# A router whose padded weights stay in the array: streamed tokens, a copy and two small transposes in a one-core graph layer

## The chip, the cores and the metric

The kernel runs on one NeuronCore of a Trainium2 chip. The metric is the device time of one execution in microseconds (us); several runs are taken and their median is compared. The engines are named as in the profile: PE is TensorE (PEld its weight loads), DVE is VectorE, ACT is ScalarE, POOL is GpSimd, SP is SyncE.

## What is computed

A layer over 6250 nodes with 256 features: layer norm, a sum over 106250 edges with a two-layer perceptron, a linear attention over all nodes, a residual, a second layer norm, and a mixture of 8 experts of which each node uses the best two. The change touches only the router of that last part:

```python
logits = tokens @ router_w.T                      # 6250 x 256 times 256 x 8
probs = softmax(logits)
rw, re = top_k(probs, 2); rw = rw / max(rw.sum(), 1e-12)
combine = zeros(N, 8).at[arange(N)[:, None], re].set(rw)
out = tokens
for e in range(8):
    out = out + combine[:, e:e+1] * (gelu(tokens @ w1[e] + b1[e]) @ w2[e] + b2[e])
```

`x` then becomes `x + out`, which is the result.

## The kernel before, in words

The nodes are cut into 49 tiles of 128 rows (the last has 106), and two tiles make a step: 25 steps, 0 to 24, the last with one tile. A first part normalises all nodes, writes a 16-bit table of them to device memory, and accumulates the attention's key-value matrix. The main loop (`main_program`, line 358) then goes through the steps, and every engine runs the same hand-written list `ORDER` (line 342), from which it takes its own part of each key. A key belongs to a step shifted by `AHEAD` (line 354): the edge sums ("hot", "agg", "h") are made two steps ahead, the attention and the router ("g") for the step itself, the experts ("m": "l1", "gelu", "l2", "add", numbered 0 to 7) one step behind. So while step 22's router runs, the experts 5 to 7 of step 21 stand beside it. Where the text says step 22 it means the pass of the list with the router of step 22. The numbers of the kernel before are used for all lines.

POOL gathers the table rows of each tile's edges: 18 indirect DMAs for each tile (line 624), into a ring of two halves. A gather into a half waits for the edge sum of the tile that used it last (line 649). PE's edge sum "agg 1 0" waits for the second tile's rows (line 1081).

The router (PE, lines 1061 to 1075) waits for the split, transposed tokens `tokT` and for each of the two tiles issues six products (`PASSES`, line 64: high times high, high times low and low times high, each over two halves of the 256 features). The tokens are the stationary side, 128 columns, and the router weights `wr` the moving side, 8 columns:

```python
last = pe.matmul(ps_g[1][0:r, t * NE:(t + 1) * NE], tokT[:, v, ap, k, t * P:t * P + r],
                 wr[:, wp, k, :], start=n == 0, stop=n == len(PASSES) * KH - 1,
                 skip_group_check=True)
```

The logits land as rows of nodes with 8 columns. On DVE the key "weigh" (lines 1465 to 1503) waits for them (`c_lg`), takes the 8 largest values in order (MAX8, line 1470), their indices, and the negated maximum (line 1475). ACT then makes the exponentials with their sums (line 845), for which it changes its function table and, for the next "gelu", changes it back. DVE goes on with reciprocals, the two weights and `comb`.

In `ORDER` the router is followed by "weigh", "l2 5", "l1 7", "add 5", "agg 1 1", "l2 6", "agg 1 2", "gelu 7", "add 6", "h 1", "l2 7", "add 7". Each engine keeps to this order. On PE "l2 7" (line 987) waits for the high part of gelu 7 from ACT (line 777), for its low part from DVE (lines 1385 and 1386, in the rows L1351), and for "add 5" from DVE (line 991). On DVE "weigh" and "add 5" stand ahead of the low part of gelu 7; on ACT the exponentials stand ahead of gelu 7 (line 771). The high part for "l2 5" is gelu 5's, for "l2 6" gelu 6's.

`stage_w` (line 131) holds weights on their way in, and is not used in the main loop.

Of the kernel before, what the change touches and what calls it, by code (L numbers as in the profile page):

```python
# [106 lines left out]
def gps_layer(nc, x_d, src_d, dst_d, w, out_d):  # L107
    with ExitStack() as ctx:
# [20 lines left out]
        wr = sb("wr", [P, 2, KH, NE], F32R)  # L129
# [114 lines left out]
        combT = sb("combT", [NE, 2 * P])  # L244
# [55 lines left out]
        c_tk, c_khi, c_klo = count("tokT_in_psum", 1), count("tokT_hi", 1), count("tokT_lo", 1)  # L300
        c_lg, c_top, c_et, c_comb = count("logits", 1), count("top_logits", 1), count("top_exp", 1), count("combine_weights", 1)
# [28 lines left out]
        def halves(b):  # L330
# [20 lines left out]
                       "out", "ln2", "tok", "tokT", "toksplit", "router", "weigh"),  # L351
# [231 lines left out]
        def _(pool):  # L583
# [4 lines left out]
            pool.memset(ones[:, :], 1.0).then_inc(s_const, 1)  # L588
            pool.iota(tile_base[:, :], [[P, TILES]], base=0, channel_multiplier=0,
# [11 lines left out]
            pool.wait_ge(s_const, 8)  # L601
            pool.affine_select(out=ident[:, :], in_=ident[:, :], compare_op=ALU.not_equal, fill=1.0, base=0,
                               pattern=[[-1, P]], channel_multiplier=1).then_inc(s_const, 1)
            for b in range(P // HD):

                pool.wait_ge(s_const, 9 + b)
                pool.memset(headmask[b * HD:(b + 1) * HD, b * HD:(b + 1) * HD], 1.0).then_inc(s_const, 1)
            pool.wait_ge(s_const, 9 + P // HD)
# [50 lines left out]
        def _(act):  # L659
# [63 lines left out]
            act.activation(wr[:, 0], wr_f[:, :, :], ACT.Copy).then_inc(s_wrs, 1)  # L723
# [23 lines left out]
            def stage(key, s, arg, v):  # L747
# [89 lines left out]
                elif key == "toksplit":  # L837
# [3 lines left out]
                    act.activation(tokens(tokT[:, v, 0], s), tokens(halves(ps_g[0]), s), ACT.Copy).then_inc(c_khi.sem, 1)  # L841
                elif key == "weigh":
# [27 lines left out]
        def _(pe):  # L870
            pe.wait_ge(s_const, 9 + P // HD)
# [106 lines left out]
            def stage(key, s, arg, v):  # L978
# [82 lines left out]
                elif key == "router":  # L1061
# [3 lines left out]
                    c_qs.wait(pe, s, 1)  # L1065
                    r = rows(s)
                    for t in range(tiles_of(s)):
                        n = 0
                        for wp, ap in PASSES:
                            for k in range(KH):  # L1070
                                last = pe.matmul(ps_g[1][0:r, t * NE:(t + 1) * NE], tokT[:, v, ap, k, t * P:t * P + r],  # L1071
                                                 wr[:, wp, k, :], start=n == 0, stop=n == len(PASSES) * KH - 1,
                                                 skip_group_check=True)
                                n += 1
# [487 lines left out]
```

## Time and profile before

| | |
|---|---|
| median of three runs | 1414.3 us (1411.83, 1414.3, 1414.6) |
| the profiled execution | 1412.54 us, span 1410.6 us |
| mean granted TensorE clock | 0.952 of full speed |
| PE busy | 1209.1 us, 86% |
| DVE, ACT busy | 962.5 us, 706.0 us |
| POOL busy | 914.2 us, 65% |
| shares of the chain that ended last | POOL 51%, issue 20%, PE 17%, DVE 6% |

The span reaches from the first to the last instruction; 1.9 us of the execution's time lie around it. "Issue" is time in which an engine waited for nothing that the profile shows; on POOL it is the 0.30 us between two gathers. Starts are in us from the span's beginning. In a timeline row the second number is the time that the instructions lasted together, and the brackets at the end give the engine's idle time before them and what ended it. Matmuls overlap, so the time from one group to the next is read from their starts.

### The profile page before, as it was taken

To read this page: it belongs to the slowest core of one execution; us is meant where nothing else is said; L and a number is where in the kernel's file an instruction comes from. 1 tells how busy PE (TensorE), PEld (TensorE's weight loads), DVE (VectorE), ACT (ScalarE), POOL (GpSimd) and SP (SyncE) were. 2 spreads that over 40 slices of the span, in tenths; PEclk is the share of its full clock that TensorE was granted. 3 is DMA by queue.
4 is the path that set the end of the run, shared out by engine and by line. 5 is a ranking of instruction groups with operands and counts; after the bars stand their busy time and mean duration, and the time that the engine had idled before them with its cause. 6 is when DMAs were issued, how large, how long until landed. Compare 5 with 4: busy or idle time off the path is not lost.

```text
span 1410.6 us, 26929 instructions
## 1 busy us (share of the span) xinstructions
PE 1209.1 (86%) x8447; PEld 1047.5 (74%) x8447; DVE 962.5 (68%) x2658; ACT 706.0 (50%) x1413; POOL 914.2 (65%) x916
## 2 busy tenths in 40 slices
PE   0048997869989988898989989989899899899997
PEld 0036776658878877787879878878788788788887
DVE  7957655656767767765876767758757677677664
ACT  4654443435635553555455535545555455455554
POOL 1247775477777777777777777777777777772000
PEclk9999998989989999998999989989989899899999
DMA  9875553234444444444444444444444344441000
GB/s 278 280 237 162 162 151 111 77 108 130 124 117 121 131 125 114 121 129 118 122 120 133 123 110 126 130 117 124 120 127 128 108 130 129 116 121 59 19 12 12
DMA packets 116953, 175.65 MB, mean 125 GB/s; under 512 B 32219, under 2 KB 88371, under 8 KB 116914
## 3 DMA queue, kind: packets, MB, share of 16 engines
q0 software_dynamic: 42400, 115.71, 28.8%
q10 hardware_dynamic: 35964, 33.61, 7.8%
q1 hardware_dynamic: 38550, 25.85, 6.1%
q8 instruction: 20, 0.33, 0.1%
q14 instruction: 19, 0.16, 0.0%
HBM read 155.89 MB, written 19.20 MB: 124 GB/s over the span
## 4 chain that ended last, share of the span: by engine, by line
POOL 51%; issue 20%; PE 17%; DVE 6%; DMA 3%; ACT 2%; SPq 0%; POOLq 0%; DVEq 0%; ACTq 0%
POOL ring L624 51%; PE bank L948 4%; PE bank L961 3%; PE bank L915 3%; PE bank L878 3%; DMA area<-xn_scratch 1%; DMA ring<-table_scratch,idx_stage 1%; DMA area<-in_x 1%; DVE ring L1253 1%; PE bank L925 1%; PE bank L903 1%; DVE lstat L1234 1%; PE bank L1071 1%; ACT wkv L777 0%; DVE area L1392 0%
## 5 line engine op out<-in xcount | busy, mean ns | idle before, releaser
L624 POOL DMA_INDIRECT ring<-table_scratch,idx_stage x882 | 891.8, 1011 | 300.6 <-issue 267.2
L961 PE MATMUL bank<-we,wkv 128*128 128x256 f32 (+1 forms) x2352 | 344.2, 297 | 6.5 <-DVE wkv L1351 3.8
L961 PEld LDWEIGHTS bank<-we,wkv 128*128 128x128 f32 (+1 forms) x2352 | 310.7, 196 | 21.2 <-ACT wkv L777 6.1
L948 PE MATMUL bank<-tokT,we 128*128 128x256 f32 (+1 forms) x2400 | 322.4, 286 | 0.0
L948 PEld LDWEIGHTS bank<-tokT,we 128*128 128x128 f32 x2400 | 301.5, 193 | 0.0
L878 PE MATMUL bank<-ring,onehot 128*128 128x512 f16 x882 | 230.7, 403 | 72.2 <-DMA ring<-table_scratch,idx_stage 60.9
L1351 DVE TENSOR_TENSOR wkv<-area,wkv 128x512 fp32r<-128x512 f32 (+1 forms) x200 | 135.8, 679 | 163.3 <-ACT wkv L777 163.3
L771 ACT ACTIVATE area<-bank,be 128x256 f32<-128x256 f32 (+1 forms) x400 | 165.1, 464 | 77.8 <-PE bank L948 77.2
L878 PEld LDWEIGHTS bank<-ring,onehot 128*128 128x128 f16 x882 | 78.5, 101 | 161.4 <-DVE onehot L1280 48.9
L1392 DVE SCALAR_TENSOR_TENSOR area<-bank,comb,area 128x256 f32<-128x256 f32 (+1 forms) x392 | 169.2, 472 | 17.1 <-PE bank L961 16.9
L1280 DVE TENSOR_TENSOR onehot<-iota_h,dst_rel 128x768 f16<-128x768 f16 x147 | 137.6, 953 | 3.5
L777 ACT ACTIVATE wkv<-area 128x512 fp32r<-128x512 f32 (+1 forms) x200 | 124.6, 623 | 21.6 <-PE bank L961 15.9
L835 ACT ACTIVATE area<-area,gnm,gy 128x256 f32<-128x256 f32 (+1 forms) x49 | 26.9, 595 | 198.4 <-DVE gnm L1458 198.4
L915 PE MATMUL bank<-wkv,xT 128*128 128x512 f32 (+1 forms) x294 | 84.0, 423 | 0.5 <-ACT xT L731 0.5
L903 PE MATMUL bank<-ident,area 128*128 128x128 f32 (+1 forms) x98 | 21.0, 302 | 69.8 <-DMA area<-xn_scratch 68.5
L845 ACT ACTIVATE etop<-top,ntop 128x8 f32<-128x8 f32 (+1 forms) x49 | 14.4, 294 | 129.8 <-DVE ntop L1475 129.8
L903 PEld LDWEIGHTS bank<-ident,area 128*128 128x128 f32 (+1 forms) x98 | 12.1, 150 | 75.2 <-POOL we L613 60.2
L974 PE MATMUL bank<-ident,area 128*128 128x128 f32 (+1 forms) x392 | 57.6, 279 | 7.1 <-ACT area L835 3.5
L771 ACT ACT_TABLE_LOAD x49 | 62.9, 1283 | 0.9
L793 ACT ACTIVATE xT<-bank 128x512 fp32r<-128x512 f32 (+1 forms) x25 | 14.7, 587 | 94.3 <-PE bank L974 94.3
L915 PEld LDWEIGHTS bank<-wkv,xT 128*128 128x128 f32 (+1 forms) x294 | 53.7, 196 | 10.4 <-ACT xT L731 0.8
L1071 PEld LDWEIGHTS bank<-wr,tokT 128*128 128x128 f32 (+1 forms) x294 | 49.5, 249 | 9.0 <-issue 4.4
(153 smaller groups left out, 1548.1 us busy)
## 6 DMA issues: line engine op xcount, KB each, us to landing
ring<-table_scratch,idx_stage POOLq DMA_INDIRECT x882
area<-xn_scratch ACTq DMA_DIRECT2D x48, 256.0 KB
area<-in_x SPq DMA_DIRECT2D x12, 512.0 KB, 7.0
table_scratch<-ring SPq DMA_DIRECT2D x6, 1024.0 KB, 7.3
area<-xn_scratch ACTq DMA_DIRECT2D x48, 128.0 KB, 2.3
area<-in_x ACTq DMA_DIRECT2D x24, 256.0 KB
out<-area ACTq DMA_DIRECT2D x24, 256.0 KB
xn_scratch<-area SPq DMA_DIRECT2D x3, 1024.0 KB
```

The lines of the kernel that those rows point to most:

```text
L624: pool.indirect_dma_start(out=ring[:, u, j, :].bitcast(F32), out_offset=None, in_=table_d.bitcast(F32), in_offset=bass.IndirectOffsetOnAxi ...
L771: last = act.activation(tokens(gact[:, i % 2], s)[:, half], tokens(halves(ps_l1[i % 2]), s)[:, half], ACT.Gelu, bias=be1[:, i, half:half + 1])
L777: act.activation(tokens(gT[:, i % 2, 0], s), tokens(gact[:, i % 2], s), ACT.Copy).then_inc(c_ghi.sem, 1)
L878: return pe.matmul(ps_agg[:, :], onehot[:, u, j, :], ring[:, u, j, :], start=j == 0, stop=j == J - 1)
L915: last = pe.matmul(ps_kvp[u][0:r, :], mxT[:, u, ap, k, 0:r], wkv[:, wp, k, :], start=n == 0, stop=n == len(PASSES) * KH - 1)
L948: last = pe.matmul(tokens(halves(bank_), s)[:, half], weight[:, wp, k, half * P:(half + 1) * P], tokens(act_parts[:, ap], s)[:, k], start= ...
L961: last = pe.matmul(halves(bank_)[0:r, t, :], act_parts[:, ap, k, t * P:t * P + r], weight[:, wp, k, :], start=n == 0, stop=n == len(pairs) ...
L974: last = pe.transpose(halves(bank_)[:, k, t * P:t * P + r], src[0:r, t, k * P:(k + 1) * P], ident[0:r, 0:r])
L1071: last = pe.matmul(ps_g[1][0:r, t * NE:(t + 1) * NE], tokT[:, v, ap, k, t * P:t * P + r], wr[:, wp, k, :], start=n == 0, stop=n == len(PAS ...
L1280: return dve.tensor_tensor(onehot[:, u, c:c + n], iota_h[:, :].rearrange("p (o c) -> p o c", o=1).broadcast_to([P, n, P]), dst_rel[:, u, c ...
L1351: return dve.tensor_tensor(tokens(parts_[:, 1], s), tokens(whole, s), tokens(parts_[:, 0], s).bitcast(F32), ALU.subtract)
L1392: last = dve.scalar_tensor_tensor(out=acc[0:r, v, t, :], in0=halves(ps_l2[i % 2])[0:r, t, :], scalar=comb[0:r, v, t, i:i + 1], in1=acc[0:r ...
```

## The change

The router weights are padded with zeros to 128 columns and become the stationary side, and both tiles' tokens, 256 columns, the moving side: 6 matmuls instead of 12. The logits then stand transposed, 8 rows by 256 columns, in `ps_g[1]`. ACT copies them to `logT` ("lgcopy"), and PE turns them back with one transpose for each tile into another place of `ps_g[1]` ("lgback"), from where "weigh" reads. `logT` and `combT` are now views of `stage_w`. In the list, "lgcopy" follows the router, and "lgback" and "weigh" follow "l2 5".

```diff
-        wr = sb("wr", [P, 2, KH, NE], F32R)
+        wr = sb("wr", [P, 2, KH, P], F32R)
...
-        combT = sb("combT", [NE, 2 * P])
+        combT, logT = stage_w[0:NE, 0, 0, :], stage_w[0:NE, 0, 1, :]
...
-                 "hot 1 1", "hot 1 2", "gelu 6", "agg 1 0", "router", "weigh", "l2 5", "l1 7", "add 5", "agg 1 1",
+                 "hot 1 1", "hot 1 2", "gelu 6", "agg 1 0", "router", "lgcopy", "l2 5", "lgback", "weigh", "l1 7", "add 5", "agg 1 1",
...
+            pool.memset(wr[:, :, :, :].bitcast(F32), 0.0).then_inc(s_const, 1)
...
-            act.activation(wr[:, 0], wr_f[:, :, :], ACT.Copy).then_inc(s_wrs, 1)
+            act.wait_ge(s_const, 10 + P // HD)
+            act.activation(wr[:, 0, :, 0:NE], wr_f[:, :, :], ACT.Copy).then_inc(s_wrs, 1)
...
+                elif key == "lgcopy":
+                    c_lgT.wait(act, s, 1)
+                    c_lg.wait(act, s, 0)
+                    n = SUPER * P if tiles_of(s) == SUPER else LAST_ROWS
+                    act.activation(logT[:, 0:n], ps_g[1][0:NE, 0:n], ACT.Copy).then_inc(c_lgc.sem, 1)
...
+                    n = 0
+                    for wp, ap in PASSES:
+                        for k in range(KH):
+                            last = pe.matmul(tokens(halves(ps_g[1]), s)[:, 0], wr[:, wp, k, :], tokens(tokT[:, v, ap], s)[:, k],
+                                             start=n == 0, stop=n == len(PASSES) * KH - 1, skip_group_check=True)
+                            n += 1
+                    last.then_inc(c_lgT.sem, 1)
+                elif key == "lgback":
+                    c_lgc.wait(pe, s, 1)
+                    pe.sem_inc(s_gate, 1)
                     r = rows(s)
                     for t in range(tiles_of(s)):
-                        n = 0
-                        for wp, ap in PASSES:
-                            for k in range(KH):
-                                last = pe.matmul(ps_g[1][0:r, t * NE:(t + 1) * NE], tokT[:, v, ap, k, t * P:t * P + r],
-                                                 wr[:, wp, k, :], start=n == 0, stop=n == len(PASSES) * KH - 1,
-                                                 skip_group_check=True)
-                                n += 1
+                        last = pe.transpose(ps_g[1][0:r, 2 * P + t * NE:2 * P + (t + 1) * NE], logT[:, t * P:t * P + r],
+                                            ident[0:NE, 0:NE])
                     last.then_inc(c_lg.sem, 1)
...
-                        inc(dve.max(top[0:r, t, :], ps_g[1][0:r, t * NE:(t + 1) * NE]))
+                        inc(dve.max(top[0:r, t, :], ps_g[1][0:r, 2 * P + t * NE:2 * P + (t + 1) * NE]))
```

The other lines of the diff count one more constant in `s_const`, write the low part of `wr` into its first 8 columns (line 1269), read the logits at their new place (line 1474) and name the new keys.

On PE, in step 22, the stretch from the router to "l2 7" (the last two rows) stood so before:

```order
L1071 MATMUL bank<-wr,tokT 128x8 [waits q_normed,tokT_lo,tokT_hi]
L1071 MATMUL bank<-wr,tokT 128x8 x11
L961 MATMUL bank<-we,wkv 128x256 [waits expert_added,gelu_lo,gelu_hi]
L961 MATMUL bank<-we,wkv 128x256 x11
L948 MATMUL bank<-tokT,we 128x256 [waits gelu]
L948 MATMUL bank<-tokT,we 128x256 x11
L961 MATMUL bank<-we,wkv 128x256 [waits expert_added,gelu_lo,gelu_hi]
L961 MATMUL bank<-we,wkv 128x256 x11
L961 MATMUL bank<-we,wkv 128x256 [waits expert_added,gelu_lo,gelu_hi]
L961 MATMUL bank<-we,wkv 128x256 x11
```

The same stretch of PE in step 22 stands so now (lines of the changed kernel; 1077 is the router, 1086 the transposes of "lgback", 969 and 956 the experts' "l2" and "l1"):

```order
L1077 MATMUL bank<-tokT,wr 128x256 [waits q_normed,tokT_lo,tokT_hi]
L1077 MATMUL bank<-tokT,wr 128x256 x5
L969 MATMUL bank<-we,wkv 128x256 [waits expert_added,gelu_lo,gelu_hi]
L969 MATMUL bank<-we,wkv 128x256 x11
L1086 MATMUL bank<-ident,stage_w 128x8 [waits logitsT_copied]
L1086 MATMUL bank<-ident,stage_w 128x8
L956 MATMUL bank<-tokT,we 128x256 [waits gelu]
L956 MATMUL bank<-tokT,we 128x256 x11
L969 MATMUL bank<-we,wkv 128x256 [waits expert_added,gelu_lo,gelu_hi]
L969 MATMUL bank<-we,wkv 128x256 x11
L969 MATMUL bank<-we,wkv 128x256 [waits expert_added,gelu_lo,gelu_hi]
L969 MATMUL bank<-we,wkv 128x256 x11
```

The router has half its matmuls, and the instruction that gives DVE its logits now stands behind "l2 5". In steps up to 21, "agg 1 1" and "agg 1 2" stand on either side of "l2 6" in both kernels.

On ACT, in step 22, from gelu 6's last part to gelu 7, it was:

```order
L777 ACTIVATE wkv<-area 128x512 [waits expert_l2,gelu]
L845 ACT_TABLE_LOAD
L845 ACTIVATE etop,esum<-top,ntop 128x8 [waits top_logits]
L845 ACTIVATE etop,esum<-top,ntop 128x8
L771 ACT_TABLE_LOAD [waits gelu_lo]
L771 ACTIVATE area<-bank,be 128x256 [waits expert_l1]
```

And on ACT in the same place it is now:

```order
L780 ACTIVATE wkv<-area 128x512 [waits expert_l2,gelu]
L849 ACTIVATE stage_w<-bank 8x256 [waits logits,logitsT]
L853 ACT_TABLE_LOAD
L853 ACTIVATE etop,esum<-top,ntop 128x8 [waits top_logits]
L853 ACTIVATE etop,esum<-top,ntop 128x8
L774 ACT_TABLE_LOAD [waits gelu_lo]
L774 ACTIVATE area<-bank,be 128x256 [waits expert_l1]
```

The copy of the logits stands ahead of the table load for the exponential, and waits for the router. DVE and SP keep their order; POOL has one instruction more, the memset.

## Rows read from the trace of the kernel before

**Rows 1.** POOL's groups by line, 240 us to 1410 us: count, busy us, mean ns, idle before.

```profile
L624 POOL DMA_INDIRECT ring<-table_scratch,idx_stage x774 | 784.7, 1014 | 260.2 <-issue 234.6 <-PE bank L878 25.6
```

**Rows 2.** Waits of PE, whole span: us in total, times, longest us.

```profile
PE bank L878 <- DMA ring<-table_scratch,idx_stage: 60.9, 18, 5.2
```

**Rows 3.** Timeline of PE, step 21: "agg 1 0", the router's neighbour, and "l2 7".

```profile
1259.53 1.47 PE L878 MATMUL bank<-ring,onehot 128*128 128x512 f16 x6 [1.28 <-DMA ring<-table_scratch,idx_stage]
...
1268.88 1.78 PE L961 MATMUL bank<-we,wkv 128*128 128x256 f32 x12
```

**Rows 4.** Timeline of PE, step 22: router, "l2 5", "l1 7", "l2 6", "l2 7".

```profile
1302.86 1.47 PE L1071 MATMUL bank<-wr,tokT 128*128 128x8 f32 x12 [1.11 <-ACT tokT L841]
1304.19 1.68 PE L961 MATMUL bank<-we,wkv 128*128 128x256 f32 x12
1305.71 1.58 PE L948 MATMUL bank<-tokT,we 128*128 128x256 f32 x12
1307.12 1.60 PE L961 MATMUL bank<-we,wkv 128*128 128x256 f32 x12
1310.18 1.67 PE L961 MATMUL bank<-we,wkv 128*128 128x256 f32 x12 [1.46 <-DVE wkv L1351]
```

**Rows 5.** Timeline of DVE, step 22: first of "weigh", and gelu 7's low part.

```profile
1304.65 0.24 DVE L1470 MAX8 top<-bank 128x8 f32<-128x8 f32 x2
...
1309.40 0.68 DVE L1351 TENSOR_TENSOR wkv<-area,wkv 128x512 fp32r<-128x512 f32 x1
```

**Rows 6.** Timeline of ACT, step 22: gelu 7's high part.

```profile
1308.60 0.63 ACT L777 ACTIVATE wkv<-area 128x512 fp32r<-128x512 f32 x1
```

**Rows 7.** Timeline of POOL: the first work after its constants.

```profile
21.49 2.91 POOL L613 TENSOR_TENSOR wkv<-stage_w,wkv 128x512 fp32r<-128x512 f32 x2 [18.33 <-ACT wkv L682]
```

**Rows 8.** Timeline of ACT, step 23: the copy of `combT`, 8 rows by 256.

```profile
1315.59 0.35 ACT L785 ACTIVATE combT<-bank 8x256 f32<-8x256 f32 x1
```

**Rows 9.** Timeline of DVE, step 21: first of "weigh", and gelu 7's low part.

```profile
1262.90 0.24 DVE L1470 MAX8 top<-bank 128x8 f32<-128x8 f32 x2
...
1267.45 0.68 DVE L1351 TENSOR_TENSOR wkv<-area,wkv 128x512 fp32r<-128x512 f32 x1
```

**Rows 10.** Timeline of PE, step 23: router, "l2 5", "l2 6", "l2 7".

```profile
1342.18 1.47 PE L1071 MATMUL bank<-wr,tokT 128*128 128x8 f32 x12 [0.90 <-ACT tokT L841]
1343.51 2.75 PE L961 MATMUL bank<-we,wkv 128*128 128x256 f32 x12
...
1347.95 1.59 PE L961 MATMUL bank<-we,wkv 128*128 128x256 f32 x12
1350.48 1.67 PE L961 MATMUL bank<-we,wkv 128*128 128x256 f32 x12 [0.94 <-ACT wkv L777]
```

**Rows 11.** Stretches of PE: window, its length, PE busy, PEclk (granted share), DMA share, GB/s.

```profile
252.00:256.00 4.00, 3.92 (x19) 0.64 0.25 70
264.00:268.00 4.00, 4.00 (x27) 1.00 0.34 98
...
1344.00:1346.00 2.00, 2.00 (x11) 0.50 0.03 8
```

**Rows 12.** Timeline of PE, step 24 (one tile): router and "l2 7".

```profile
1378.37 0.69 PE L1071 MATMUL bank<-wr,tokT 128*106 128x8 f32 x6 [0.56 <-issue]
...
1384.70 1.66 PE L961 MATMUL bank<-we,wkv 128*128 128x256 f32 x12 [1.25 <-DVE wkv L1351]
```

**Rows 13.** Timeline of ACT, step 24: table load and exponential.

```profile
1379.37 1.28 ACT L845 ACT_TABLE_LOAD   x1
1380.67 0.30 ACT L845 ACTIVATE etop<-top,ntop 106x8 f32<-106x8 f32 x1
```

**Rows 14.** Timeline of DVE, step 24: first of "weigh".

```profile
1380.00 0.17 DVE L1470 MAX8 top<-bank 106x8 f32<-106x8 f32 x1
```

**Rows 15.** Timeline of PE, first step of the main loop: two work groups after waits.

```profile
250.74 0.66 PE L974 MATMUL bank<-ident,area 128*128 128x128 f32 x4 [2.04 <-ACT area L824]
...
262.18 0.84 PE L974 MATMUL bank<-ident,area 128*128 128x128 f32 x4 [2.15 <-ACT area L835]
```

More of the change, by code:

```diff
@@ L300, in gps_layer @@
         c_tk, c_khi, c_klo = count("tokT_in_psum", 1), count("tokT_hi", 1), count("tokT_lo", 1)
+        c_lgT, c_lgc = count("logitsT", 1), count("logitsT_copied", 1)
         c_lg, c_top, c_et, c_comb = count("logits", 1), count("top_logits", 1), count("top_exp", 1), count("combine_weights", 1)
@@ L350, in gps_layer @@
                  "g": ("trans", "split", "q", "qexp", "gin1", "relu", "norm", "recip", "spread", "norm2", "qsplit",
-                       "out", "ln2", "tok", "tokT", "toksplit", "router", "weigh"),
+                       "out", "ln2", "tok", "tokT", "toksplit", "router", "lgcopy", "lgback", "weigh"),
                  "m": ("combT", "combcopy", "bias2", "accbias", "l1", "gelu", "l2", "add", "store")}
@@ L600, in _ @@
                       allow_small_or_imprecise_dtypes=True).then_inc(s_const, 1)
-            pool.wait_ge(s_const, 8)
+            pool.wait_ge(s_const, 9)
             pool.affine_select(out=ident[:, :], in_=ident[:, :], compare_op=ALU.not_equal, fill=1.0, base=0,
@@ L604, in _ @@
             for b in range(P // HD):
-                pool.wait_ge(s_const, 9 + b)
+                pool.wait_ge(s_const, 10 + b)
                 pool.memset(headmask[b * HD:(b + 1) * HD, b * HD:(b + 1) * HD], 1.0).then_inc(s_const, 1)
-            pool.wait_ge(s_const, 9 + P // HD)
+            pool.wait_ge(s_const, 10 + P // HD)
             for n in range(EARLY_W):
@@ L870, in _ @@
         def _(pe):
-            pe.wait_ge(s_const, 9 + P // HD)
+            pe.wait_ge(s_const, 10 + P // HD)
             pe.wait_ge(s_ctlchain, 2)
@@ L1175, in control_chunks @@
                 dve.wait_ge(s_dst, 48)
-                dve.wait_ge(s_const, 9 + P // HD)
+                dve.wait_ge(s_const, 10 + P // HD)
                 dve.tensor_tensor(d_bad, d_next, d_cur, ALU.is_lt).then_inc(s_ctlchain, 1)
@@ L1268, in _ @@
             dve.wait_ge(s_wrs, 1)
-            dve.tensor_tensor(wr[:, 1], wr_f[:, :, :], wr[:, 0].bitcast(F32), ALU.subtract).then_inc(s_wrs, 1)
+            dve.tensor_tensor(wr[:, 1, :, 0:NE], wr_f[:, :, :], wr[:, 0, :, 0:NE].bitcast(F32), ALU.subtract).then_inc(s_wrs, 1)
             def relative(u, tile):
@@ L1473, in stage @@
                     for t in range(nt):
-                        inc(dve.max_index(topi[0:r, t, :], top[0:r, t, :], ps_g[1][0:r, t * NE:(t + 1) * NE]))
+                        inc(dve.max_index(topi[0:r, t, :], top[0:r, t, :], ps_g[1][0:r, 2 * P + t * NE:2 * P + (t + 1) * NE]))
                     dve.tensor_scalar(ntop[0:r, 0:nt], top[0:r, 0:nt, 0], -1.0, None, ALU.mult).then_inc(c_top.sem, 1)
```

## The prediction

> **What bounds the kernel now.** I read the chain of waits first: POOL's gathers hold half of it, so the second view is POOL's own group. From 240 us on, 774 gathers keep POOL busy for 784.7 us and cost 234.6 us of issue; only 25.6 us of its idle time are put down to PE [rows 1]. That is 1019 us for 43 tiles, 23.7 us for a tile and 47.4 us for a step, with nothing between the gathers that PE could shorten. The third view is the list of PE's waits: 18 times it stood waiting for gathered rows, 60.9 us in all and at most 5.2 us [rows 2]. So in the loop PE is the follower, and what it saves in a step it waits longer for the next gather. The last of these waits is 1.28 us before 1259.53, in step 21 [rows 3]. Behind it PE has all its rows in time, and the remaining 151 us are a chain on PE, DVE and ACT. The change can only be felt there, in the routers of steps 21, 22, 23 and 24.
>
> The fourth view is the timeline of that tail. What the reader is to see in it: after each router PE runs "l2 5", "l1 7" and "l2 6" and then stands before "l2 7", 1.46 us in step 22, waiting for DVE [rows 4]. DVE is late because the chain of small operations of "weigh" and "add 5" lies between MAX8 and gelu 7's low part: 1304.65 to 1309.40, 4.75 us [rows 5]. ACT's part is done at 1309.23 [rows 6], just before. So "l2 7", and with it the whole next step, is timed by when MAX8 may begin, not by PE.
>
> **The change, part by part.**
>
> Edits outside the router. The memset of `wr` comes in POOL's first microseconds, ahead of 18.33 us of waiting [rows 7]; the zeros are awaited later, by one small copy on ACT. `combT` and `logT` in `stage_w` cost no instruction. No DMA is added. All at nothing; without that cover the memset would cost under 1 us, by an estimate from the 1.45 us that POOL needs for a subtraction of the same 512 columns (two in 2.91 us) [rows 7].
>
> The router on PE. Twelve matmuls took 1302.86 to 1304.19, 1.33 us [rows 4]. Six with 256 columns: twelve of "l1 7" take 1305.71 to 1307.12, 1.41 us, so six take 0.71 [rows 4]. Saved: 0.6.
>
> The two transposes. Before, no matmul has 8 stationary rows and 8 moving columns. Bounds: nothing, if they hide in their neighbours, and 0.38 us, twice the 0.11 of the old router's matmuls (1.33 / 12) [rows 4] with a tail of 0.15. I take 0.2 us of PE, and 0.35 us from their start until DVE sees the logits. PE's own balance is then -0.4 us for a step.
>
> The copy on ACT is new: 0.35 us, as for the equal shape of `combT` [rows 8]. It starts when the router ends, while "l2 5" keeps PE for 1.52 us [rows 4], and is done a microsecond before PE wants it. Only step 0 has no "l2 5" between; there PE would wait about 0.5 us for the copy, early in the loop, where it follows POOL anyway. Behind the copy on ACT stand the table load and the exponentials, which wait for MAX8 anyway.
>
> The new place of "weigh" is the costly part. Let R be the start of the router. Before, MAX8 began at R + 1.79 in step 22, straight behind earlier DVE work [rows 4, 5]. Now the logits come at R + 0.71 (router) + 1.52 ("l2 5") + 0.35 = R + 2.58, and with a hand-over R + 2.65: 0.85 us later. What queues behind it on DVE is the rest of "weigh", "add 5", and the low part of gelu 7, for which "l2 7" waits; on ACT the exponentials and gelu 7. Nothing else hides it.
>
> - Step 21: MAX8 from 1262.90 to about 1263.3, and the low part of gelu 7 from 1267.45 [rows 9] to 1267.9, ready for PE at 1268.6. "l2 7" began at 1268.88 [rows 3], because the edge sums stand between. It comes about 0.25 earlier: **-0.25**.
> - Step 22: "l2 7" was at R + 7.32 and comes at R + 8.17: **+0.85**.
> - Step 23: it was at R + 8.30 [rows 10], because PE ran at 0.50 of its clock by 1344 [rows 11], behind a wait of 0.90 us and the old router, so that "l2 5" and "l1 7" took 4.44 us in place of 2.93 [rows 4, 10]. With the new router's longer matmuls I expect that stretch at the full clock, so R + 8.17: **-0.1**. With the low clock kept it is +0.45.
> - Step 24, one tile: MAX8 was at R + 1.63 and "l2 7" at R + 6.33 [rows 12, 14]. Six matmuls of 106 columns lie between 0.55 and 0.71; with 0.64, "l2 5" and one transpose MAX8 comes at R + 2.5: **+0.85**. The table load of 1.28 us moves behind a copy of at most 0.35, from R + 1.0 to R + 1.35, and ends at R + 2.6, before the exponential is due, 0.67 behind MAX8 as before, at R + 3.15 [rows 13, 14].
>
> In the row of step 24 the exponential begins 0.02 us after the load's end [rows 13]. The Trainium skill (ScalarE: Activation LUTs, What ACT_TABLE_LOAD costs) adds a drain of about 1.38 us to each load; by that the exponential of step 24 would wait until R + 4.0, and the sum would be 0.85 higher. The trace disagrees with it here, and the row decides.
>
> The sum of the four is +1.35 us with the clock high. After the last "l2 7" all that follows stands behind it on PE, so it carries to the end.
>
> The clock is the term that is least sure. PE's wait before "l2 7" grows: "l2 6" ends 0.4 earlier and "l2 7" comes 0.85 later, so 1.46 becomes 2.7 us in steps 22 and 23, and about 2 in step 24. After 1.46 us the clock stayed high. After a wait of 2.04 us PE ran at 0.64 in the next stretch, after one of 2.15 it kept 1.00 [rows 11, 15]. A low stretch costs 4.44 - 2.93 = 1.5 us [rows 4, 10], between 2.4 and 1.2 GHz. With waits above both of these I count one low stretch for the two steps: **+1.5**. Ends: none, and three (+4.5).
>
> The Trainium skill (TensorE: Matmul & The Clock Gate, Part 1) has it that the low clock is the default and that activity lifts it; by that a longer gap before "l2 7" is a cost in each step. The rows speak half for it, so it is the second rival below.
>
> Against the profiled execution's own 1412.54 us the forecast is 1412.54 + 1.35 + 1.5 = 1415.4. That execution was a quick one: the four times known are 1411.83, 1412.54, 1414.3 and 1414.6, mean 1413.3. I lay the sum on this mean: 1413.3 + 2.85 = **1416.2 us**, 1.9 above the median of 1414.3, which is 0.13%. A measurement of this kernel can tell about 0.2%, 2.8 us, from no change.
>
> **The rivals.**
>
> 1. The clock stays high in all three waits. For it: 2.15 us without a drop. Against it: 2.04 us with one. 1413.3 + 1.35 = 1414.7.
> 2. Slower: the longer wait before "l2 7" drops the clock in each of steps 22 and 23, perhaps 24 too. The place is the stretch after "l2 7", where PE has no gap that would take the loss; the price is 1.5 us each; it decides from a wait somewhere above 2 us, of which the rows show both outcomes. 1413.3 + 1.35 + 3.0 = 1417.7, with three 1419.2.
> 3. DVE's delay is hidden, and only PE's saving counts: -0.4 in three steps, nothing in step 24, and step 23's "l2 7" back at R + 7.3, a microsecond earlier. 1413.3 - 2.2 = 1411.1. For it: step 21, where the edge sums cover. Against it: in steps 22 and 24 "l2 7" waits for DVE's row already [rows 4, 12].
> 4. The change pays in every step, because PE is 86% busy and paces the loop: 24 times -0.4 is -9.6, so 1403.7. Against it: POOL's gathers without a gap and PE's 18 waits [rows 1, 2].
>
> **How the numbers follow.** Forecast 0.45, rival 1 0.18, rival 2 0.28, rival 3 0.06, rival 4 0.02, and 0.01 for what I don't see. Slower by over 0.2% means above 1417.1: rival 2, and a quarter of the forecast, since runs alone differ by 2.8 us: 0.39. Faster means below 1411.5: most of rival 3 and rival 4: 0.06. Within: 0.55. The range leaves out rivals 3 and 4 and the end of rival 2, and takes in rival 1 with a quick set of runs: 1413.0 to 1419.2. With both signs small and no change likeliest, the forecast's own range is 1414.8 to 1417.6.
>
> **What would show it.** In the changed kernel's profile: POOL's row of 774 gathers as it is, and PE's waits for gathered rows a few tenths longer. The router as 6 matmuls in 0.7 us, no low clock beside it. "l2 5" before two transposes of some 0.2 us. MAX8 idle before it, waiting for PE's transposes, some 0.8 us in step 22. "l2 7" waiting about 2.7 us in steps 22 and 23, and after one of them a stretch with PEclk 0.5. I am wrong if MAX8 comes no later after the router than 1.8 us, if "l2 7" waits no longer than 1.5, or if the tail from the last gather wait to the end, 151 us, gets shorter.

## The result, and the profile after

The changed kernel took 1424.7 us (median of 1423.8, 1424.71 and 1427.62): 1.0076 times the kernel before, with an interval of 1.0039 to 1.0113. Run again beside 20 runs of the kernel before it took 1423.97 us against 1412.81: 1.0082, interval 1.0061 to 1.0103. The forecast was 1416.2 with a range up to 1419.2: the side was right, the size was not. The profiled execution took 1423.8 us, span 1422.0, against 1410.6 before.

First PE's timeline in step 22, the counterpart of [rows 4]: router, "l2 5", the two transposes, "l1 7", "l2 6", "l2 7".

```profile
1306.53 0.95 PE L1077 MATMUL bank<-tokT,wr 128*128 128x256 f32 x6 [1.11 <-ACT tokT L844]
1307.33 1.59 PE L969 MATMUL bank<-we,wkv 128*128 128x256 f32 x12
1308.85 0.28 PE L1086 MATMUL bank<-ident,stage_w 8*128 8x8 f32 x2
1309.06 1.70 PE L956 MATMUL bank<-tokT,we 128*128 128x256 f32 x12
1310.61 1.59 PE L969 MATMUL bank<-we,wkv 128*128 128x256 f32 x12
1314.82 1.67 PE L969 MATMUL bank<-we,wkv 128*128 128x256 f32 x12 [2.62 <-DVE wkv L1364]
```

This is what the prediction had drawn: a router of 0.80 us, two transposes of 0.21 behind "l2 5", and "l2 7" at R + 8.29 after a wait of 2.62 us for DVE. DVE's timeline of the same step says why: MAX8 stands idle for PE's transposes, and begins at R + 2.76.

```profile
1309.29 0.25 DVE L1483 MAX8 top<-bank 128x8 f32<-128x8 f32 x2 [0.88 <-PE bank L1086]
...
1314.04 0.68 DVE L1364 TENSOR_TENSOR wkv<-area,wkv 128x512 fp32r<-128x512 f32 x1
```

The groups of the page and the list of PE's waits answer to the copy's duration [rows 8] and to PE's waits [rows 2]: the copy takes 0.37 us, MAX8 waits 101.5 us in all for the transposes, and the waits for gathered rows grew from 60.9 to 77.2 us. POOL's 774 gathers from 240 us on took 783.8 us, against 784.7 [rows 1].

```profile
L1483 DVE MAX8 top<-bank 128x8 f32<-128x8 f32 (+1 forms) x49 | 6.1, 165 | 101.5 <-PE bank L1086 101.5
L849 ACT ACTIVATE stage_w<-bank 8x256 f32<-8x256 f32 (+1 forms) x25 | 9.2, 368 | 126.6 <-PE bank L1077 126.6
```

```profile
PE bank L886 <- DMA ring<-table_scratch,idx_stage: 77.2, 21, 5.1
```

Where the 11.4 us between the two spans lie is read from a few starts that both traces have (before: [rows 3, 4, 10, 12]; R is the router's start; the last "l2 7" of the changed kernel is shown below the table, at 1390.25):

| stretch | before | after | difference |
|---|---|---|---|
| start to "agg 1 0" of step 21 | 1259.53 | 1261.67 | +2.14 |
| to R of step 22 | 43.33 | 44.86 | +1.53 |
| to R of step 23 | 39.32 | 40.36 | +1.04 |
| to R of step 24 | 36.19 | 36.03 | -0.16 |
| to "l2 7" of step 24 | 6.33 | 7.33 | +1.00 |
| to the end | 25.90 | 31.75 | **+5.85** |

The first two rows are not the change's. Of the kernel before there are five more traces below that are the same up to the router of step 22 (before_wide, gap24, gap24_long, before_fill, before_shift), and there "agg 1 0" of step 21 starts between 1259.52 and 1266.30 and R of step 22 comes 44.66 to 48.10 us behind it; in the changed kernel's own two traces the numbers are 1261.67 and 44.86, 1257.20 and 44.96. The trace before was the quickest of its kind in this stretch. This is PE in before_wide, with a longer wait for the gather than the changed kernel's 3.86:

```profile
1261.23 2.74 PE L878 MATMUL bank<-ring,onehot 128*128 128x512 f16 x6 [5.03 <-DMA ring<-table_scratch,idx_stage]
```

What is the change's lies behind R of step 22: 107.7 us to the end of the span before, 115.5 and 118.5 in the two traces of the changed kernel.

Half of the 11.4 us lies behind the last "l2 7", in a pass that the change does not touch: the experts of the last tile, 106 rows. This is PE's timeline there, after:

```profile
1390.25 1.67 PE L969 MATMUL bank<-we,wkv 128*128 128x256 f32 x12 [1.78 <-DVE wkv L1364]
1391.76 1.44 PE L956 MATMUL bank<-tokT,we 128*128 128x106 f32 x12
...
1395.13 1.46 PE L969 MATMUL bank<-we,wkv 128*106 128x256 f32 x6
1396.38 5.20 PE L956 MATMUL bank<-tokT,we 128*128 128x106 f32 x24
1401.38 1.57 PE L969 MATMUL bank<-we,wkv 128*106 128x256 f32 x6
```

and this the same place before:

```profile
1386.20 1.45 PE L948 MATMUL bank<-tokT,we 128*128 128x106 f32 x12
...
1389.57 0.96 PE L961 MATMUL bank<-we,wkv 128*106 128x256 f32 x6
1390.37 2.78 PE L948 MATMUL bank<-tokT,we 128*128 128x106 f32 x24
```

The same 24 products of 106 columns took 5.20 us in place of 2.78. Stretches of PE in the changed kernel (window, length, PE busy, granted clock) give the reason: from 1398 to 1406 the clock is at 0.50, 1.2 GHz, while PE is busy all the time by the count of the profile. In the trace before, the stretches from 1386 to 1406 all read 1.00. The first row here is the stretch behind the last wait for a gather, in step 21, which was 3.86 us long this time (1.28 before [rows 3]); the next two are the stretches behind the waits of 2.62 and 2.42 us in steps 22 and 23, where the clock stayed high.

```profile
1261.00:1266.00 5.00, 4.33 (x19) 0.66 0.30 82
1314.00:1318.00 4.00, 3.18 (x27) 1.00 0.22 68
1354.00:1358.00 4.00, 3.03 (x26) 1.00 0.08 27
```

```profile
1394.00:1398.00 4.00, 4.00 (x23) 0.67 0.20 66
1398.00:1402.00 4.00, 4.00 (x20) 0.50 0.00 0
1402.00:1406.00 4.00, 4.00 (x21) 0.50 0.00 0
1406.00:1410.00 4.00, 3.85 (x23) 0.63 0.02 4
```

The theory to test: **A**, the longer waits before "l2 7" lower the clock, and in the last pass it stays low. Rivals: the new products, copy and transposes cost the time themselves; or the last pass falls by itself, whatever the change does (**B**).

### The profile page after: what moved, and what is told of

The parts are those of the page before. It is cut to its first block, busy times and chain, and to the rows that moved or that the text cites. A ratio compares the mean times of both kernels' runs of the same rounds, so it can differ in the third digit from the quotient of the medians.

```text
span 1422.0 us, 26815 instructions
## 1 busy us (share of the span) xinstructions
PE 1204.4 (85%) x8352; PEld 1033.2 (73%) x8352; DVE 959.3 (67%) x2658; ACT 715.3 (50%) x1438; POOL 913.5 (64%) x917
## 4 chain that ended last, share of the span: by engine, by line
POOL 52%; issue 20%; PE 15%; DVE 6%; DMA 3%; ACT 2%; SPq 1%; POOLq 0%; DVEq 0%; ACTq 0%
POOL ring L626 52%; PE bank L956 4%; PE bank L969 3%; PE bank L923 3%; PE bank L886 3%; DMA area<-xn_scratch 2%; DVE ring L1266 1%; DMA area<-in_x 1%; PE bank L933 1%; DVE lstat L1247 1%; PE bank L911 1%; DMA ring<-table_scratch,idx_stage 1%; DVE area L1405 0%; PE bank L982 0%; PE bank L1077 0%
## 5 line engine op out<-in xcount | busy, mean ns | idle before, releaser
L969 PE MATMUL bank<-we,wkv 128*128 128x256 f32 (+1 forms) x2352 | 336.5, 293 | 8.1 <-DVE wkv L1364 6.8
L956 PE MATMUL bank<-tokT,we 128*128 128x256 f32 (+1 forms) x2400 | 326.3, 287 | 0.0
L969 PEld LDWEIGHTS bank<-we,wkv 128*128 128x128 f32 (+1 forms) x2352 | 307.0, 195 | 25.5 <-ACT wkv L780 8.4
L886 PE MATMUL bank<-ring,onehot 128*128 128x512 f16 x882 | 236.1, 410 | 85.7 <-DMA ring<-table_scratch,idx_stage 77.2
L1483 DVE MAX8 top<-bank 128x8 f32<-128x8 f32 (+1 forms) x49 | 6.1, 165 | 101.5 <-PE bank L1086 101.5
L849 ACT ACTIVATE stage_w<-bank 8x256 f32<-8x256 f32 (+1 forms) x25 | 9.2, 368 | 126.6 <-PE bank L1077 126.6
L911 PEld LDWEIGHTS bank<-ident,area 128*128 128x128 f32 (+1 forms) x98 | 11.3, 143 | 77.0 <-POOL we L615 60.0
L982 PEld LDWEIGHTS bank<-ident,area 128*128 128x128 f32 (+1 forms) x392 | 44.6, 143 | 10.6 <-issue 6.5
```

The lines of the kernel that those rows point to most:

```text
L886: return pe.matmul(ps_agg[:, :], onehot[:, u, j, :], ring[:, u, j, :], start=j == 0, stop=j == J - 1)
L911: last = pe.transpose(halves(ps_mt[u])[:, k, 0:r], mxn[0:r, u, k * P:(k + 1) * P], ident[0:r, 0:r])
L956: last = pe.matmul(tokens(halves(bank_), s)[:, half], weight[:, wp, k, half * P:(half + 1) * P], tokens(act_parts[:, ap], s)[:, k], start= ...
L969: last = pe.matmul(halves(bank_)[0:r, t, :], act_parts[:, ap, k, t * P:t * P + r], weight[:, wp, k, :], start=n == 0, stop=n == len(pairs) ...
L982: last = pe.transpose(halves(bank_)[:, k, t * P:t * P + r], src[0:r, t, k * P:(k + 1) * P], ident[0:r, 0:r])
```

## The experiments

All ratios are to the kernel before, run on the same chip in the same job; its median was 1412.8 to 1415.0 us in the four jobs. Whole times carry a spread that has nothing to do with the tail: in the traces of the two kernels, and of those that differ from them only behind it, "agg 1 0" of step 21 starts anywhere between 1257.2 and 1266.3.

### The changed kernel again, and "weigh" back ahead of "l2 5"

**after_again** has no edit.

> The changed kernel once more, for its spread and a second trace. Its first trace was 11.4 us longer in span than the kernel before: 2.1 before the last gather wait, 1.5 in a low-clock stretch behind that wait, 1.9 in the waits before l2 7 of steps 22 to 24, and 5.9 in 13 us at half clock in the last pass, the experts of the one tile of 106 rows. Theory A (the late weigh causes it, and the longer waits before l2 7 bring the low clock in the last pass): the same again, 1424 us, the low clock in the last pass again. Theory B (the low clock in the last pass is chance, and the last pass is at its edge in both kernels): runs spread over 1417 to 1428 us, and a trace may have no low stretch there.

1423.97 us, ratio 1.0082 (1.0061 to 1.0103); the six runs lie between 1422.5 and 1427.0. In this trace the half clock began right behind the last "l2 7" and held until 1407:

```profile
1388.00:1392.00 4.00, 4.00 (x21) 0.50 0.02 4
...
1404.00:1408.00 4.00, 3.85 (x19) 0.54 0.00 0
```

From "l2 7" (1385.85) to the end of the span (1420.7) it took 34.85 us, 8.95 more than before.

**early_back** keeps the new products, and gives DVE the logits earlier:

```diff
-"router", "lgcopy", "l2 5", "lgback", "weigh", "l1 7",
+"router", "lgcopy", "lgback", "weigh", "l2 5", "l1 7",
```

> The changed kernel with the two transposes back directly behind the copy, ahead of l2 5. PE then waits some 0.9 us for the copy, MAX8 comes at about R + 2.0 in place of R + 2.8, and l2 7 of steps 22 and 24 waits about 1.8 us in place of 2.6. Theory A: 1415 to 1417 us, without the low clock in the last pass. Theory B: 1 us less than the changed kernel in the tail, the low clock in the last pass as often as there. If the new matmuls or the memset were the cause and not the order: no gain, 1424 us.

1425.9 us, ratio 1.0066 (1.0038 to 1.0094), no gain that can be told. PE now stands 0.43 to 0.56 us for the copy, MAX8 comes at R + 1.91 in step 22, and the wait before the last "l2 7" is down to 0.94 us, less than the 1.25 of the kernel before [rows 12]. The last pass fell all the same, in this timeline of PE:

```profile
1393.63 1.67 PE L969 MATMUL bank<-we,wkv 128*128 128x256 f32 x12 [0.94 <-ACT wkv L780]
...
1399.91 5.20 PE L956 MATMUL bank<-tokT,we 128*128 128x106 f32 x24
```

The seven runs go from 1416.4 to 1428.0. Theory A in its simple form, the longer the wait the sooner it falls, does not explain this one. Its profiled run, 1427.3 us, also stood at half clock behind the last wait for a gather, as traces of the kernel before do.

### 256 columns in the last pass

**after_wide** and **before_wide** let the first expert products of the last tile stream 256 columns, 150 of which nobody reads:

```diff
-product_T(ps_l1[i % 2], we1[:, :, i], tokT[:, v], s)
+product_T(ps_l1[i % 2], we1[:, :, i], tokT[:, v], 0 if tiles_of(s) == 1 else s)
```

> The changed kernel with the first expert products of the last tile streaming 256 columns in place of 106; the 150 more are not read. At full clock they are paced by their weight loads and should cost about 0.01 us a matmul, 1 to 2 us in all; but PE is busier in the last pass. If the low clock there is lifted by this, 5.9 us come back less those 1 to 2: 1419 to 1421 us. If the low clock stays, the pass gets longer by up to 10 us, since 96 matmuls of 256 columns take 0.21 us each at half clock: 1425 to 1434 us.

1419.4 us, ratio 1.0042 (1.0025 to 1.006): 4.6 us below the changed kernel. The low clock came behind the wait before the last "l2 7" here too, but it was gone after 3.4 us (stretches of PE):

```profile
1391.90:1395.30 3.40, 3.40 (x19) 0.50 0.00 0
1395.30:1400.00 4.70, 4.70 (x36) 1.00 0.17 56
```

Like stretches stood behind the waits of steps 22 and 23. Three of them at 1.5 us and the 1.35 us of DVE's delay are what the second rival had added up: 1419.2. It is the widened kernel that meets this sum, not the one that was forecast.

> The kernel before with the same wide products in the last pass. Its trace had no low clock there: theory A expects 1 to 2 us more, 1415 to 1417 us. Theory B expects that some executions of the kernel before had it too, so the median falls or stays and the spread gets smaller: 1411 to 1414 us.

1411.7 us, ratio 0.9995 (0.998 to 1.0009). The wide products cost nothing that the time can tell (0.8 us from "l2 7" to the end in its trace) and bring nothing where the last pass does not fall.

### The waits filled

**fill_waits** puts unused products on PE ahead of "l2 7", into a bank that is free by then; DVE and ACT are as in the changed kernel (the lines that put the key "fill" into the list are left out here). **fill24** does it in step 24 alone, **fill2223** in steps 22 and 23 alone.

```diff
+elif key == "fill" and isinstance(s, int) and s >= STEPS - 3:
+    c_h.wait(pe, STEPS - 1, 1)
+    for n in range(20 if s < STEPS - 1 else 14):
+        pe.matmul(ps_agg[:, 0:D], we2[:, 0, 0, 0, 0:P], we2[:, 0, 0, 1, :], start=True, stop=True,
+                  skip_group_check=True)
```

> The changed kernel, with 20 unused products of 256 columns (14 in step 24) on PE ahead of l2 7 in steps 22 to 24, so that PE is not idle while DVE works on weigh; DVE and ACT untouched. It adds work whose result nobody reads. Theory A (idle time before l2 7 lowers the clock): no stretch below full clock from 1300 us to the end, l2 7 at most 0.3 us later, time 1416 to 1419, 5 to 8 below the changed kernel. Theory B: the last pass is still at half clock for 13 to 20 us, and the time stays at 1423 to 1425.

1414.3 us, ratio 1.0007 (0.9992 to 1.0023), twelve runs between 1412.8 and 1419.3. Stretches of PE:

```profile
1305.00:1325.00 20.00, 19.77 (x159) 1.00 0.10 33
...
1392.00:1396.00 4.00, 4.00 (x37) 1.00 0.21 70
1396.00:1400.00 4.00, 3.25 (x29) 1.00 0.00 0
```

"l2 7" still began at R + 8.29, 8.09 and 7.33, as in the changed kernel, so DVE's delay is all there. By the medians it costs 1.0 us against the kernel before (-1 to +3); by the traces 2.0, from R of step 22 to the end: 109.7 us against 107.7. The rest of the loss, 1.0082 - 1.0007 = 0.75% or some 10 us, went when PE's three idle places were filled. That the new products, the copy and the transposes cost it themselves is out: they are all in this kernel.

> The changed kernel with 14 unused products on PE ahead of l2 7 in step 24 alone; the waits of steps 22 and 23 stay open. Filling all three waits gave 1414.3. Theory A1 (the wait of step 24 decides over the last pass): the last pass at full clock, 1416 to 1419; what is left to 1414 are the stretches of steps 22 and 23. Theory A2 (the last pass falls for what steps 22 and 23 leave behind): still 13 us at half clock, 1422 to 1425.

> The changed kernel with 20 unused products on PE ahead of l2 7 in steps 22 and 23 alone; the wait of step 24 stays open. Theory A1: the last pass is at half clock for 13 us or more, 1420 to 1424, 1 to 3 below the changed kernel. Theory A2: last pass at full clock, 1414 to 1417.

fill24: 1419.9 us, ratio 1.0045 (1.0026 to 1.0065), runs 1416.5 to 1428.3. fill2223: 1420.1 us, 1.0058 (1.0036 to 1.0079), runs 1416.7 to 1429.2. Each brings back some 30 to 45%, with wide intervals, so neither A1 nor A2 holds alone, and both spread over 12 us. The profiled run of fill24 fell behind a wait that was filled:

```profile
1392.80 1.84 PE L1092 MATMUL bank<-we 128*128 128x256 f32 x14
1394.75 1.67 PE L969 MATMUL bank<-we,wkv 128*128 128x256 f32 x12
...
1401.03 5.20 PE L956 MATMUL bank<-tokT,we 128*128 128x106 f32 x24
```

and that of fill2223 kept 2.4 GHz behind one that was left open, as long as in the changed kernel:

```profile
1392.45 1.66 PE L969 MATMUL bank<-we,wkv 128*128 128x256 f32 x12 [1.78 <-DVE wkv L1369]
...
1398.09 2.78 PE L956 MATMUL bank<-tokT,we 128*128 128x106 f32 x24
```

The 1420.4 us of that run were lost ahead of the tail: its "agg 1 0" of step 21 began at 1263.80, and from there to the end it took 154.6 us, as in fill_waits.

**before_fill**, 10 such products in steps 22 and 23 and 8 in step 24 of the kernel before, is the control.

> The kernel before with 10 unused products on PE ahead of l2 7 in steps 22 and 23 and 8 in step 24: the control for the filled waits, and a try at a version that beats both. If the fills pay only where the change opened the waits: 1411 to 1414, no more than 1.5 to 2 below the kernel before, which had one low stretch of 3.4 us in this part. If they pay in any kernel: 1404 to 1408.

1414.35 us, ratio 1.0005 (0.9989 to 1.0022): fills pay only where the change had opened the waits. In its trace "l2 7" of step 24 began at R + 6.34, where it was before, and no run was above 1416.2.

### The waits opened in the kernel before

**late_router** keeps the old twelve products, without copy and transposes, and moves them and "weigh" behind "l2 5":

```diff
-"agg 1 0", "router", "weigh", "l2 5", "l1 7",
+"agg 1 0", "l2 5", "router", "weigh", "l1 7",
```

> The kernel before with router and weigh moved behind l2 5 in the list: the old twelve products, no copy and no transposes, but MAX8 as late as after the change (router + 1.5 + 1.3 us). Theory A (the late place of weigh costs the time): the waits before l2 7 are 2 to 3 us, the last pass falls to half clock, and the time is 1418 to 1424. Rival (the new products, the copy or the transposes cost it): 1413 to 1415, last pass at full clock.

1419.3 us, ratio 1.0045 (1.0028 to 1.0063), runs 1417.6 to 1423.4. The late place alone, without any of the new instructions, costs half of the change's loss. "l2 7" waited 2.74, 2.54 and 1.89 us, more than in the changed kernel, and behind the first two the clock was at 1.2 GHz; the last pass kept 2.4 GHz in the profiled run.

```profile
1315.50:1318.80 3.30, 3.30 (x18) 0.50 0.00 0
1356.50:1359.80 3.30, 3.30 (x19) 0.50 0.04 16
1393.00:1397.00 4.00, 4.00 (x34) 1.00 0.00 0
```

**gap24** and **gap24_long** delay DVE in the last step alone, by two unused additions ahead of the low part of gelu 7 (0.68 and 0.22 us; in the long one the second is of the same size as the first):

```diff
+if i == NE - 1 and isinstance(s, int) and s == STEPS - 2:
+    dve.tensor_tensor(stage_w[:, 0, 0:2, :], stage_w[:, 0, 0:2, :], stage_w[:, 1, 0:2, :], ALU.add)
+    dve.tensor_tensor(stage_w[:, 0, 2, 0:64], stage_w[:, 0, 2, 0:64], stage_w[:, 1, 2, 0:64], ALU.add)
```

> The kernel before with two unused operations of DVE, together about 0.9 us, ahead of the low part of gelu 7 in the last step alone, so that the wait before l2 7 of step 24 is about 2 us in place of 1.25; its result is read by nobody. Theory A (this one wait decides over the last pass): the last pass falls to half clock, +0.8 and +6 to 8 us, 1419 to 1422. Theory B (it falls for what came before it, or by chance): 1413 to 1415, with the last pass at full clock.

> The kernel before with two unused operations of DVE of 0.6 us each ahead of the low part of gelu 7 in the last step alone: the wait before l2 7 of step 24 becomes about 2.2 us (1.62 with the shorter pair, where nothing was lost), more than the 1.78 of the changed kernel; no other instruction of PE or ACT differs from the kernel before. Theory A1 (idle time there is enough): last pass at half clock in most runs, +0.9 and +6 to 8, 1419 to 1422. Rival (it takes the new router's products or transposes as well): 1413 to 1415, last pass at full clock.

gap24: 1411.9 us, ratio 0.9991 (0.9978 to 1.0005), with a wait of only 1.62 us. gap24_long: 1418.1 us, 1.0021 (1.0 to 1.0042), runs from 1412.2 to 1425.1. In its trace the wait is 2.06 us, and the last pass did not fall:

```profile
1397.14 1.67 PE L961 MATMUL bank<-we,wkv 128*128 128x256 f32 x12 [2.06 <-DVE wkv L1351]
1398.65 1.44 PE L948 MATMUL bank<-tokT,we 128*128 128x106 f32 x12
```

That run lost its time elsewhere, which the kernel before can do too: 6.8 us lie ahead of "agg 1 0" of step 21 (1266.30 against 1259.53), where POOL's gathers took longer (793.2 us against 784.7), and 4.8 at half clock behind the last wait for a gather (1267 to 1276). So a wait of 2 us before the last pass isn't enough by itself, and 0.94 with the fall (early_back) shows that it isn't needed.

### The last pass moved, without idle time

**before_shift** puts 21 unused products ahead of "l2 7" of step 24 in the kernel before, more than fill the wait; **fill_shift** is fill_waits with 24 in place of 14 there.

> The kernel before with 21 unused products on PE ahead of l2 7 of step 24 alone, more than fill its wait there: l2 7 and the last pass begin about 1.3 us later, and PE is busy all the way to them. Theory B1 (only idle time lowers the clock): 1413.5 + 1.3 = 1414 to 1416, last pass at full clock. Theory B2 (the narrow products of the last pass are at the edge by themselves, and their moment decides): the last pass falls in some or most of the runs, 1415 to 1422, with runs above 1419.

> The changed kernel with its three waits filled as before, but 24 unused products in step 24 in place of 14: the last pass begins about 1.2 us later, without idle time ahead of it. With 14 the time was 1414.3 and no run above 1419.3. Theory B1: 1415 to 1416.5. Theory B2: last pass at half clock in some or most runs, 1417 to 1423.

before_shift: 1420.1 us, ratio 1.0031 (1.0004 to 1.0057). The twelve runs fall into two groups: five from 1412.8 to 1416.8 and seven from 1419.9 to 1426.1; the kernel before had three of its 23 runs in this job between 1420 and 1422. The profiled run, 1424.3, is one of the second group. Its last pass fell with PE busy from the router on, and took 31.62 us from "l2 7" to the end, 5.7 more than before; another 4.3 us were lost behind the last wait for a gather (47.59 us from "agg 1 0" to R of step 22):

```profile
1388.26 2.68 PE L1079 MATMUL bank<-we 128*128 128x256 f32 x21
1390.78 1.60 PE L961 MATMUL bank<-we,wkv 128*128 128x256 f32 x12
1392.22 1.44 PE L948 MATMUL bank<-tokT,we 128*128 128x106 f32 x12
...
1396.76 5.20 PE L948 MATMUL bank<-tokT,we 128*128 128x106 f32 x24
```

fill_shift: 1416.7 us, ratio 1.0022 (1.0004 to 1.004), eight runs at 1414.4 to 1417.7 and four from 1419.6 to 1422.0; the profiled one, 1415.9, kept 2.4 GHz. B1 is out: the last pass of the *old* kernel fell without idle time ahead of it, as that of fill24 did. B2 is not shown by this. The experiment moved the pass by 1.11 us and put 21 unused products ahead of it, and does not tell the two apart; the other six runs of the slower group may have fallen in the same place, but they have no trace. And fill_waits begins the pass at the changed kernel's own moment, counted from the router, and keeps 2.4 GHz, so that moment alone is not what the changed kernel falls by.

### Other places for "weigh"

**weigh_last** is the changed kernel with "weigh" behind gelu 7:

```diff
-"l2 5", "lgback", "weigh", "l1 7", "add 5", "agg 1 1",
-"l2 6", "agg 1 2", "gelu 7", "add 6", "h 1", "l2 7", "add 7"]
+"l2 5", "lgback", "l1 7", "add 5", "agg 1 1",
+"l2 6", "agg 1 2", "gelu 7", "weigh", "add 6", "h 1", "l2 7", "add 7"]
```

> The changed kernel with weigh moved behind gelu 7 in the list, so that the low part of gelu 7 no longer stands behind weigh on DVE; router, copy and transposes as in the change. Theory A (the longer wait before l2 7 lowers the clock, above all in the last pass): l2 7 begins at about R + 6.5 in steps 22 and 23 and R + 6 in step 24 (R: start of the router), the waits before it fall to about 1 us, the last pass keeps the full clock, and the time is 1413 to 1416. Theory B (the last pass is slow for another reason: its windows, or the chip): l2 7 as early, but the last pass still has 13 us at half clock, 1419 to 1423.

1430.1 us, ratio 1.0109 (1.0088 to 1.0129): worse, though "l2 7" came at R + 6.6 as expected. The wait went on to the next reader of DVE's results, the transposes of the weights (L1009, "combT"), in step 24 too, where they waited 1.60 us; behind that the last pass fell (the last row), and the stretch from "l2 7" to the end was 34.99 us, 9.1 more than before:

```profile
1318.78 1.67 PE L969 MATMUL bank<-we,wkv 128*128 128x256 f32 x12 [0.94 <-ACT wkv L780]
...
1324.70 0.38 PE L1009 MATMUL bank<-ident,comb 128*8 128x128 f32 x2 [1.94 <-DVE area L1405]
...
1407.22 5.19 PE L956 MATMUL bank<-tokT,we 128*128 128x106 f32 x24
```

**best_new** is weigh_last with "combT" and its copy moved behind "l1 1", the bias product moved behind "gin1", and the wide last pass; **best_old** does the same to the kernel before, "weigh" behind gelu 7 included. The diff shows the start of the list alone.

```diff
-"hot 0 0", "combT", "combcopy", "q", "loadxn", "qexp", "l1 1", "gelu 1", "bias2", "store", "accbias", "gin1",
+"hot 0 0", "q", "loadxn", "qexp", "l1 1", "combT", "combcopy", "gelu 1", "gin1", "bias2", "store", "accbias",
```

> A try at a version that beats both: the changed kernel with weigh behind gelu 7, the transposes of the weights (combT and its copy) moved from behind l1 0 to behind l1 1, the bias product behind the first GIN product, and the last tile's first expert products streaming 256 columns, of which 150 are read by nobody. The wait of 1.9 us ahead of the weights' transposes, which cost weigh_last its gain, should go. l2 7 at R + 6.6, waits before it about 1 us, last pass at full clock but for one stretch: 1408 to 1413. If the waits move on again: 1415 to 1425.

> The same new order with the old twelve products of the router, on the kernel before: l2 7 at R + 6.6 in place of 7.3 in steps 22 and 23: 1408 to 1412. If the router's form matters beyond its place, it stands 2 us or more from best_new; if only the place of weigh matters, both come within 2 us of each other.

1430.0 us, 1.0104 (1.0084 to 1.0124), and 1428.7 us, 1.0102 (1.0083 to 1.0122). The wait moved on again, to "q", whose split inputs stand on DVE behind "weigh" and two adds (PE, then DVE, of best_new; PE's row names no releaser, but DVE's split ends 0.1 us before it):

```profile
1328.93 2.90 PE L956 MATMUL bank<-xT,wq 128*128 128x256 f32 x12 [2.49 <-issue]
```

```profile
1326.38 1.85 DVE L1405 SCALAR_TENSOR_TENSOR area<-bank,comb,area 128x256 f32<-128x256 f32 x4
1328.15 0.68 DVE L1364 TENSOR_TENSOR xT<-bank,xT 128x512 fp32r<-128x512 f32 x1
```

In the traces, R of step 22 to R of step 24 took 81.4 us in best_new and 84.8 in best_old, against 75.5 before. The two medians lie 1.3 us apart: with "weigh" in one and the same place the form of the router makes no difference that they can tell. No version here beats the kernel before.

## Why the prediction was wrong, point by point

- **What bounds the kernel: right.** POOL's gathers kept their time, PE's saving went into longer waits for them, and only the tail counted. The 3.67 us that the changed kernel's trace was late by R of step 22 are no miss of a term: a low stretch behind the last wait for a gather (3.86 us long against 1.28 [rows 3]) is part of them, and the other traces of the kernel before have waits of 2.60 to 5.11 us there and take 44.66 to 48.10 us for the same stretch.
- **Router, copy, transposes: right.** 0.80, 0.37 and 0.21 us against 0.71, 0.35 and 0.2; in step 0 PE waited 0.56 for the copy (0.5).
- **"weigh" and "l2 7": right in steps 22 to 24.** Step 22: R + 8.29 against 7.32 [rows 4], +0.97 for +0.85. Step 23: 8.08 against 8.30 [rows 10], -0.22 for -0.1. Together the two hold beyond one trace: from R of step 22 to R of step 24 the six traces of the old order have 75.2 to 75.6 us, and the changed order 76.4 wherever the clock stayed high there. Step 24: +1.00 for +0.85. The waits were 2.62, 2.42 and 1.78 for 2.7, 2.7 and about 2. Filled, so that this delay alone is left, the kernel stands 0.07% above the one before (-0.08 to +0.23%), which holds the sum of +1.35.
- **Step 21: a small miss.** Counted from the router, "l2 7" came 1.0 later, not 0.25 earlier, at the low clock of the first point. In fill_shift's trace, where the clock was high there, it came at R + 8.25 against 8.23 before: the term is nothing.
- **The clock, "+1.5, ends none and three (+4.5)": this is the step that failed.** The prediction priced a low stretch at 1.5 us, from products of 256 columns in step 23 [rows 4, 10], and looked for it only in steps 22 and 23. In the trace it came in the last pass, where it held from about 1395 to 1409 and cost 5.85 us; 8.95 in the other trace. In steps 22 and 23 the changed kernel's clock stayed high, in both traces. The second rival had the mechanism and the places, "perhaps 24 too", but the same price. With the last pass widened the time was 1419.4, its 1419.2; the last pass as it is adds the rest. The sign that both went by failed as well, the length of the wait. The kernel before already had a low stretch behind a wait of 0.90 us [rows 10, 11]; the last pass fell behind 0.94 (early_back) and behind none (fill24, before_shift), and kept 2.4 GHz behind 1.78 (fill2223), 1.89 (late_router) and 2.06 (gap24_long).

The rule that the prediction put beside it (the Trainium skill, TensorE: Matmul & The Clock Gate, Part 1: activity lifts a clock that is low by default) would have counted these waits as a cost in each step. That comes nearer to the time, but in the changed kernel only the last of the three was followed by a low stretch. Being busy was not enough to lift the clock, though: PE was busy 4.00 of 4.00 us, by the count of the profile, at 0.50 from 1398 to 1406. The same part of the Trainium skill says that the chip's look at the engine runs free of the kernel's start and that its effect varies from run to run; the spreads of 12 us in fill24 and fill2223 and the two groups of before_shift fit that.

**What stays open.** All nine timed runs of the changed kernel lie above 1422.5, while late_router, with longer waits, lies between 1417.6 and 1423.4, and fill24 and before_shift go either way by their times. That most of the loss is the half clock in the last pass (5.85 of 7.7 us and 8.95 of 10.8 behind R of step 22), and that filling PE's idle places takes it away, is shown; why this pass falls so regularly in the changed kernel, and not in others with waits as long, is not. The trace was taken for one run of each kernel, and a run without a profile does not show where its time went.

## What to carry to other kernels

Where a chain of small operations on another engine sets a matmul's start, moving its first input by a microsecond costs that microsecond; and moving it to another place in a full in-order queue only moves the wait to the next reader. A gap on TensorE must be priced by the slowest stretch that can follow it, not by the nearest one: the same fall of the clock cost 1.5 us before wide products and 6 to 9 us before a pass of narrow ones. When a kernel's runs fall into groups, fill the idle places with unused products first: it tells the clock's part from the chain's in one run.

## What the runs showed of the hardware

- The half clock held through a pass in which PE was busy without a gap, as the profile counts it: in the changed kernel 24 products of 106 columns took 5.20 us in place of 2.78, from 1396 to 1401, and the clock stayed low to about 1409. In after_wide, with 256 columns in the same place, it was back at 2.4 GHz after 3.4 us.
- Unused work can be faster than none: 54 products that nobody reads brought 1.0082 down to 1.0007 (fill_waits).
- A pass can fall to half clock with no idle time ahead of it: fill24 and before_shift, 5.20 us for the 24 products in both traces. The runs of before_shift, 21 unused products and 1.1 us away from the kernel before, lie in two groups some 9 us apart.
- ACT's table load ahead of step 24's exponential ended well before its input came: 0.85 us of waiting on DVE stood between, so the load's new place cost nothing (ACT, changed kernel):

```profile
1384.08 1.28 ACT L853 ACT_TABLE_LOAD   x1
1386.22 0.30 ACT L853 ACTIVATE etop<-top,ntop 106x8 f32<-106x8 f32 x1 [0.85 <-DVE ntop L1488]
```
